# Reordering the end of the first layer of a two-layer perceiver: weight splits, denominators, token gather, expert batches and weight reloads

## Chip, cores and metric

One Trainium2 chip, one NeuronCore. The metric is the device time of one launch in microseconds. The profile is one execution recorded by the hardware profiler; its times run from the first instruction. PE is TensorE, PEld its weight loads, DVE VectorE, ACT ScalarE, POOL GpSimd, SP the engine that issues most DMAs.

## The reference, cut to what matters

128 latent tokens x of width 256 pass through two layers. In each they attend to a context of 12544 rows of width 192, then to each other, then go through a mixture of experts; every step adds to x.

```
x = x + L0_xattn(layernorm(x), ctx)      # 8 heads of 64, softmax over 12544 rows
x = x + L0_attn(layernorm(x))            # 16 heads of 16, banded mask
x = x + L0_ffn(layernorm(x))             # shared expert + 16 experts, top 2, at most 20 tokens each
x = x + L1_xattn(layernorm(x), ctx)      # 16 heads of 16
x = x + L1_attn(layernorm(x))            # linear attention, gelu MLP
x = x + L1_ffn(layernorm(x))             # 8 experts, each takes its 32 best tokens
```

In `L0_ffn` an expert is `silu(h @ wg) * (h @ wu) @ wd` with an inner width of 352, padded to 384. A row of softmax in `L0_xattn` is divided by its denominator, the sum of its exponentials over all 12544 rows; there are 128 x 8 of them.

## The kernel before

**The two passes.** The context comes in 49 groups of two tiles of 128 rows. For each layer the kernel goes over it twice. The first pass finds, for each query and head, a maximum over the rows in two halves (`maxima`, L1377; the accumulators are first cleared by `clear_maxima`, L1317). The second pass (`second0` for layer 0, L892 on PE, L1462 on DVE) recomputes the scores at higher precision, exponentiates them on ACT (L528) and multiplies them with the values (`products`, L856). On the way DVE splits each raw group into high and low parts (`split`, L1420) and adds the exponentials into a running sum (`sum_lanes`, L1446), 128 lanes by 8 heads by 128 queries. PE takes groups in fours of tiles: `front` of two groups (values and scores), then `back` of four tiles (products); in the first round only three, L882.

**What DVE does for layer 1 in the second pass.** After the loop comes the sum of the tile before the last, then the negated constants (L1474), a wait for the layer-1 projection weights `wx1`, which POOL loads (L433, issued once the semaphore `shift` is there), the split of the key weights (`key_parts`, L1348), after the last value matmul the split of the value weights (L1341 to L1346), and then the last sum (L1481).

**Denominators.** PE sums the lanes with `ones` as weights, L969: eight matmuls that leave the sum on 64 rows each. DVE takes four reciprocals of 128x128 (L1535) and multiplies the attention result with them (L1536). Each of the four products releases an output projection on PE.

**The router and the shared expert.** After the layer-0 self-attention PE computes the router and the shared expert's gate and up products; DVE picks two experts for each token. Order on DVE: hidden product of the shared expert (L1609), one-hot matrix of tokens to slots (L1612), gates (L1615), one copy of the gathered tokens (L1618). Order on PE: shared down products (L1053), gather of the tokens by the one-hot (two matmuls through `mm`, L679), four transposes of the gates (L1062).

**The 16 experts** run in four batches of four, each on 32 columns of the array: `up0` (gate and up products, L1065), silu on ACT (L635), hidden product on DVE (`hidden0`, L1622), `turn0` (transposes, L1079) and a copy (`turned0`, L1629), `down0` (L1089), a copy (`keep_out0`, L1635), `spread0` (back to tokens, L1101). The order of the calls is written out on PE (L1108 to L1124) and on DVE (L1641 to L1661). Between the batches DVE also clears accumulators and sets constant rows for layer 1 (L1653 to L1656).

**Expert weights.** The shared expert is e = 0, the others 1 to 16, one block of 128 x 2304 f32 (1152 KB) each: 1536 columns of gate and up, 768 of down. There are 12 places for them (L170). POOL issues the loads in its own order, each behind the semaphore that says its place is free (L435 to L453), and then splits the first groups of layer 1. The last five blocks take places that are used a second time. PE waits for a block in `weights0`. Before the last batch stand 20 warming matmuls (`keep_warm(20, 2)`, L1119; the helper is L667).

```
place0 = [(e % len(places), e // len(places) + 1) for e in range(E0 + 1)]
pool.wait_ge(sem("down_s"), 1)     # shared expert done with place 0
load0(12)
pool.wait_ge(sem("down0"), 1)      # first batch done with places 1 to 4
for e in range(13, E0 + 1):
    load0(e)
```

## Time and profile before

| | us |
|---|---|
| median of 3 runs | 1167.53 (1166.42 to 1168.45) |
| profiled execution, its own time | 1163.65 |
| span of the profile | 1161.9 |
| first pass of layer 0 ends, second begins | about 118 to 125 |
| second pass of layer 0 | 125 to 559 |
| denominators, self-attention, experts | 559 to 640 |
| layer 1 | 640 to 1162 |

The chain of work that ended last goes back from the last instruction, at each step to what released it. A row of it or of the timeline gives start, duration, engine and what was done; in the timeline a bracket gives the idle time of the engine before the row and who ended it. `x16` counts instructions; a matmul in f32 is recorded as two. The granted clock (PEclk) is a share of TensorE's full 2.4 GHz.

### The profile page before, as it was taken

The page shows a single profiled execution, that of the slowest core. Times are in us where ns is not written, and L with a number is a line of the kernel's source. Part 1 is how long each engine was busy: PE and PEld are TensorE (multiplying, and loading weights), DVE is VectorE, ACT ScalarE, POOL GpSimd, SP SyncE. Part 2 cuts the span into 40 slices and gives each one's busy share as a digit, 9 for nine tenths or more (in the row PEclk, how much of TensorE's full clock was granted, in tenths as well). Part 3 has the DMA queues.
Part 4 walks back from the last instruction along what each step waited for, and adds up shares of the span by engine and source line. Part 5 has one row for each costly group of instructions (what it writes and reads, how often), then busy time and mean ns, then how long its engine had stood idle before and what let it go on. Part 6 is the DMA issues. An engine that isn't in the chain of part 4 may idle for free.

```text
span 1161.9 us, 28721 instructions
## 1 busy us (share of the span) xinstructions
PE 1116.8 (96%) x10032; PEld 929.0 (80%) x10032; DVE 666.5 (57%) x1133; ACT 662.6 (57%) x1097; POOL 217.2 (19%) x312
## 2 busy tenths in 40 slices
PE   6999899999999999999887999999999999999998
PEld 5788688888888888888764888888887888888874
DVE  5999644444444444444754788888886344444443
ACT  1888334343343343343221588878888989999420
POOL 0000100000000000000002577777760120000310
PEclk8999999999999999999999999999999999999999
DMA  3444610010111011100544577677666886555370
GB/s 137 131 143 130 269 67 27 28 36 27 27 28 35 27 27 34 29 27 27 204 164 173 170 227 237 223 229 228 223 226 207 300 312 215 198 197 188 139 305 6
DMA packets 63258, 163.42 MB, mean 141 GB/s; under 512 B 6848, under 2 KB 8320, under 8 KB 57536
## 3 DMA queue, kind: packets, MB, share of 16 engines
q1 hardware_dynamic: 54592, 119.06, 32.0%
q0 software_dynamic: 8640, 44.00, 10.0%
q8 instruction: 18, 0.29, 0.1%
q14 instruction: 8, 0.07, 0.0%
HBM read 124.21 MB, written 38.80 MB: 140 GB/s over the span
## 4 chain that ended last, share of the span: by engine, by line
PE 82%; DVE 9%; issue 6%; DMA 2%; ACT 1%; DVEq 1%; ACTq 0%; SPq 0%
PE ps L679 54%; PE ps L929 8%; PE ps L863 7%; PE ps L714 2%; PE ps L667 2%; DVE wide L1386 1%; DMA q_le<-k_mem 1%; DVE wide L1391 1%; PE ps L725 1%; PE ps L729 1%; PE ps L726 1%; PE ps L727 1%; PE ps L728 1%; PE ps L1074 1%; PE ps L1237 1%
## 5 line engine op out<-in xcount | busy, mean ns | idle before, releaser
L1454 DVE TENSOR_TENSOR wide<-wide,probs 128x1024 f32<-128x1024 f32 x97 | 118.8, 1225 | 237.5 <-ACT probs L528 237.5
L1386 DVE TENSOR_TENSOR wide<-ps,wide 128x512 f32<-128x512 f32 (+1 forms) x196 | 187.6, 957 | 28.7 <-PE ps L679 24.2
L513 ACT CAST wide<-ps 128x512 bf16<-128x512 f32 x294 | 161.9, 586 | 30.6 <-PE ps L679 25.6
L679 PE MATMUL ps<-q_ha,t_ha 128*128 128x512 f32 x392 | 156.1, 398 | 4.1 <-DVE q_le L1314 3.4
L528 ACT ACTIVATE probs<-ps 128x512 f32<-128x512 f32 x196 | 114.7, 599 | 79.3 <-PE ps L679 79.3
L538 ACT ACTIVATE probs<-ps 128x1024 f32<-128x1024 f32 x132 | 128.0, 1026 | 18.2 <-PE ps L679 16.2
L1391 DVE TENSOR_TENSOR wide<-wide 128x512 bf16<-128x512 bf16 (+1 forms) x196 | 109.1, 557 | 13.8 <-ACT wide L513 3.5
L679 PE MATMUL ps<-q_ab,q_hk 128*128 128x512 f32 x392 | 107.3, 394 | 1.4 <-DVE q_ab L1326 1.3
L679 PEld LDWEIGHTS ps<-q_ha,t_ha 128*128 128x128 f32 x392 | 74.8, 191 | 22.3 <-DVE q_le L1314 3.9
L523 ACT COPY weights_q<-ps 128x512 f32<-128x512 f32 x48 | 28.1, 586 | 106.0 <-PE ps L863 90.0
L1442 DVE COPY v_sb<-wide 128x256 f32<-128x256 f32 x98 | 28.6, 294 | 100.2 <-PE ps L929 99.6
L409 POOL DMA_DIRECT2D weights_q<-ex_in x3 | 1.6, 527 | 429.4 <-PE ps L863 429.4
L679 PE MATMUL ps<-q_hk,t_e 65*128 65x512 f32 x196 | 78.3, 400 | 0.0
L679 PE MATMUL ps<-q_le,t_e 65*128 65x512 f32 x196 | 77.2, 394 | 0.0
L679 PE MATMUL ps<-q_ab,t_ha 128*128 128x512 f32 x196 | 77.2, 394 | 0.0
L679 PE MATMUL ps<-q_ha,t_la 128*128 128x512 f32 x196 | 77.0, 393 | 0.0
L523 ACT COPY v_sb<-ps 128x512 f32<-128x512 f32 x50 | 29.3, 587 | 82.9 <-PE ps L679 82.9
L679 PE MATMUL ps<-q_ab,t_b 128*128 128x512 f32 x196 | 76.4, 390 | 0.0
L679 PEld LDWEIGHTS ps<-q_ab,q_hk 128*128 128x128 f32 x392 | 67.0, 189 | 11.6 <-DVE q_ab L1326 1.7
L929 PE MATMUL ps<-probs,v_sb 128*32 128x128 f32 x2112 | 71.5, 276 | 1.2 <-DVE v_sb L1442 1.2
L679 PE MATMUL ps<-wv_ha,t_ha 128*128 128x512 f32 (+1 forms) x196 | 68.9, 352 | 2.4 <-DVE t_b L1432 2.4
L679 PE MATMUL ps<-wv_hb,t_b 128*128 128x512 f32 (+1 forms) x196 | 66.5, 339 | 0.0
(394 smaller groups left out, 2416.8 us busy)
## 6 DMA issues: line engine op xcount, KB each, us to landing
raw<-ctx_in SPq DMA_DIRECT2D x147, 256.0 KB, 2.7
k_mem<-q_hk SPq DMA_DIRECT2D x49, 512.0 KB, 3.0
v_mem<-probs SPq DMA_DIRECT2D x49, 256.0 KB, 3.4
wide<-v_mem SPq DMA_DIRECT2D x49, 256.0 KB, 4.0
ring<-ex_in POOLq DMA_DIRECT2D x8, 1152.0 KB, 11.3
q_le<-k_mem SPq DMA_DIRECT2D x17, 512.0 KB, 4.5
q_ab<-k_mem SPq DMA_DIRECT2D x16, 512.0 KB, 4.0
q_hk<-k_mem SPq DMA_DIRECT2D x16, 512.0 KB, 4.1
```

What stands on the lines that cost most here:

```text
L513: act.copy(half16[:, c:c + 512], ps[:, back_bank(layer, q) + u, :]).then_inc(sem(f"half{layer}"), 1)
L523: act.copy(v_keep[GT * slot + j], ps[:, v_bank[j], :]).then_inc(sem("v_sb0"), 1)
L528: act.activation(e_keep[GT * slot + j][:, u * 512:(u + 1) * 512], ps[:, s_bank[j][u], :], ACT.Exp).then_inc(sem("exp0"), 1)
L538: act.activation(e_half[m % 6], ps[:, bank:bank + 2, :].rearrange("p b n -> p (b n)"), ACT.Exp).then_inc(sem("exp1"), 1)
L667: pe.matmul(ps[:, bank, 0:P], ident, ident, start=True, stop=True)
L679: return pe.matmul(o, l, r, start=(k == 0), stop=(k == n - 1), **more)
L863: last = pe.matmul(ps[64 * (k % 2):64 * (k % 2) + 64, 4, (h // 2) * P:(h // 2 + 1) * P], v_keep[GT * slot + j][:, h * 64:(h + 1) * 64], e_ ...
L929: last = pe.matmul(ps[32 * k:32 * k + 32, 4, u * P:(u + 1) * P], v_sb[j][:, h * 32:(h + 1) * 32], e_half[m % 6][:, at:at + P], start=(star ...
L1386: dve.tensor_tensor(r, ps[:, b:b + half // 512, :].rearrange("p b n -> p (b n)"), r, ALU.max)\
L1391: dve.tensor_tensor(run16, half16[:, q * half:(q + 1) * half], run16, ALU.max)\
L1442: dve.tensor_copy(v_sb[j][:].rearrange("p (h w) -> p h w", w=32)[:, :, 0:16], v_in[slot][:, j * D:(j + 1) * D].rearrange("p (h d) -> p h d ...
L1454: dve.tensor_tensor(run[:, 0:1024], run[:, 0:1024], e, ALU.add).then_inc(sem("lsum"), 1)
```

## The change

- `key_parts` and the negated constants go from the end of DVE's second pass to its start, behind the split of group 1 and ahead of the first two lane sums. The value parts go ahead of the last two sums.
- The denominators become eight matmuls with the lanes as weights and one column of `ones`, so they stand in eight columns of PSUM. DVE takes one reciprocal of 128x8 and copies the attention result to SBUF; PE then spreads the reciprocals with eight matmuls against the identity, and DVE multiplies as before.
- The gather goes ahead of the shared expert's down products on PE, the one-hot and gates ahead of its hidden product on DVE. The tokens are copied in two halves.
- The expert batches overlap on PE: the up products of the next batch precede turn and down of the one before. The 20 warming matmuls go. On DVE the memsets of layer 1 come together, with the addition of xn, behind the second batch's output copy.
- Places 5 to 11 are given to other experts, so that the loads go out in the order in which the batches use them. The reloads for e = 13 to 16 go out in two parts, gate and up behind `up0`, down behind `down0`.
- `clear_maxima` goes; the first tile of a first pass is copied instead.

```diff
-        place0 = [(e % len(places), e // len(places) + 1) for e in range(E0 + 1)]
+        first0 = (0, 1, 2, 3, 4, 9, 10, 11, 5, 6, 7, 8)
+        place0 = [(first0[e % len(places)], e // len(places) + 1) for e in range(E0 + 1)]
...
             place, loads = place0[e]
+            if e >= 13:
+                loads += 1
...
+            def load0_part(e, part):
+                pool.dma_start(places[place0[e][0]][:, part], ex0_in[e][:, part]).then_inc(sem(place_sem(e)[0]), 16)
...
             pool.wait_ge(sem("pv0"), 2 * TILES)
-            for e in range(9, 12):
+            for e in range(5, 8):
                 load0(e)
             pool.wait_ge(sem("x_done"), 1)
             load0(4)
-            load0(5)
+            load0(8)
...
             pool.wait_ge(sem("down_s"), 1)
             load0(12)
+            pool.wait_ge(sem("up0"), 1)
+            for e in range(13, E0 + 1):
+                load0_part(e, slice(0, 4 * F0T * P))
             pool.wait_ge(sem("down0"), 1)
             for e in range(13, E0 + 1):
-                load0(e)
+                load0_part(e, slice(4 * F0T * P, W0))
...
             for h in range(8):
-                last = pe.matmul(ps[64 * (h % 2):64 * (h % 2) + 64, h // 2, 0:P], ones[:],
-                                 run[:, h * P:(h + 1) * P], start=True, stop=True, skip_group_check=True)
-                if h % 2 == 1:
-                    last.then_inc(sem("den_psum"), 1)
-            keep_warm(4, 7)
+                last = pe.matmul(ps[:, 0, h:h + 1], run[:, h * P:(h + 1) * P], ones[:, 0:1],
+                                 start=True, stop=True, skip_group_check=True)
+            last.then_inc(sem("den_psum"), 1)
+            keep_warm(2, 7)
+            pe.wait_ge(sem("den"), 1)
+            for h in range(8):
+                last = pe.matmul(ps[64 * (h % 2):64 * (h % 2) + 64, 1, (h // 2) * P:(h // 2 + 1) * P],
+                                 sm[:, h:h + 1].to_broadcast([P, 64]), ident, start=True, stop=True, skip_group_check=True)
+            last.then_inc(sem("den_psum"), 1)
+            keep_warm(2, 7)
...
+            pe.wait_ge(sem("one_hot"), 1)
+            for k in range(DK):
+                mm(ps[:, 4 + k, :], xn[:, k * P:(k + 1) * P], hot0, 0, 1).then_inc(sem("gathered"), 1)
             pe.wait_ge(sem("hid0"), 1)
...
-            pe.wait_ge(sem("one_hot"), 1)
-            for k in range(DK):
-                last = mm(ps[:, 4 + k, :], xn[:, k * P:(k + 1) * P], hot0, 0, 1)
-            last.then_inc(sem("gathered"), 1)
...
+                        if b == 0 and i == 0:
+                            pe.wait_ge(sem("tokens"), k + 1)
...
             up0(0)
+            up0(1)
             turn0(0)
             down0(0)
-            up0(1)
+            up0(2)
             turn0(1)
+            down0(1)
             spread0(0)
-            down0(1)
-            up0(2)
-            spread0(1)
+            up0(3)
             turn0(2)
             down0(2)
-            keep_warm(20, 2)
-            up0(3)
-            spread0(2)
+            spread0(1)
             turn0(3)
             down0(3)
+            spread0(2)
             spread0(3)
...
-                    body0(0, 0, True)
+                    split(1, 1, True)
+                    link(dve.tensor_scalar(minus[:], ident, -1.0, None, ALU.mult))
+                    link(dve.tensor_scalar(future[:], cst[:, CONST["causal"]:CONST["causal"] + P], -1.0, None, ALU.mult))
+                    dve.wait_ge(sem("xq1_loaded"), 16)
+                    key_parts()
+                    for j in range(GT):
+                        sum_lanes(j, j, 0, j == 0)
                     body0(1, 1, True)
...
-                    sum_lanes(TILES - 2, 0, 0, False)
...
                     value_los(D, wx1[:, XQ1["wva"]:XQ1["wva"] + D], wx1[:, XQ1["wvb"]:XQ1["wvb"] + D])
-                    sum_lanes(TILES - 1, 1, 0, False)
+                    for j in range(GT):
+                        sum_lanes(TILES - GT + j, j, 0, False)
...
+            dve.wait_ge(sem("den_psum"), 1)
+            dve.reciprocal(sm[:, 0:8], ps[:, 0, 0:8]).then_inc(sem("den"), 1)
+            dve.tensor_copy(probs[:, 0:512], ps[:, 4, :]).then_inc(sem("den"), 1)
...
-                link(dve.reciprocal(probs[:, bs], ps[:, b, 0:P]))
-                dve.tensor_tensor(qt[:, bs], ps[:, 4, bs], probs[:, bs], ALU.mult).then_inc(sem("ot"), 1)
+                dve.tensor_tensor(qt[:, bs], ps[:, 1, bs], probs[:, bs], ALU.mult).then_inc(sem("ot"), 1)
...
             hidden0(0)
             turned0(0)
+            hidden0(1)
             keep_out0(0)
-            hidden0(1)
             turned0(1)
+            hidden0(2)
             keep_out0(1)
```

## Rows read from the trace of the kernel before

**Rows 1.** The page's chain that ended last: shares of the span by engine.
```profile
PE 82%; DVE 9%; issue 6%; DMA 2%; ACT 1%; DVEq 1%; ACTq 0%; SPq 0%
```
**Rows 2.** The chain in order of time: start us, us, engine, tile, line, count.
```profile
141.53 14.10 PE ps L679 x60
...
555.54 0.31 DVE wk_ha L1353
...
559.40 0.30 DVE wv_ha L1341
...
560.97 1.24 DVE wide L1454
...
562.80 0.97 DVE probs L1535
...
567.71 0.71 PE ps L679 x2
...
607.15 2.83 PE ps L1074 x32
...
612.34 1.50 PE ps L1096 x24
...
626.86 4.66 PE ps L667 x40
...
635.50 0.56 PE ps L1086 x3
```
**Rows 3.** Timeline of POOL and DVE at the start of the second pass.
```profile
126.97 0.55 POOL L433 DMA_DIRECT2D wx<-xq_in  x1
...
128.99 0.69 DVE L1451 COPY wide<-probs 128x1024 f32<-128x1024 f32 x1 [1.70 <-ACT probs L528]
...
133.62 0.28 DVE L1427 CAST t_ha<-raw 128x256 fp32r<-128x256 f32 x1
...
134.77 0.42 DVE L1432 TENSOR_TENSOR t_b<-raw,t_b 64x256 fp32r<-64x256 f32 x1
```
**Rows 4.** DMA issues: KB each, us to landing; the second row from 600 to 640.
```profile
wx<-xq_in POOLq DMA_DIRECT2D x1, 1666.0 KB, 9.3
...
wa<-ex_in POOLq DMA_DIRECT2D x1, 1152.0 KB, 14.2
...
probs<-ex_in POOLq DMA_DIRECT2D x1, 1152.0 KB, 5.4
```
**Rows 5.** Timeline of PE: two rows behind a pause.
```profile
124.60 0.50 PE L679 MATMUL ps<-wv_ha,t_ha 128*128 128x512 f32 x1 [2.41 <-DVE t_b L1432]
...
600.97 2.93 PE L1053 MATMUL ps<-ring,qt 128*128 128x256 f32 x6 [2.08 <-DVE qt L1609]
```
**Rows 6.** Windows: PE, PEld, DVE, ACT, POOL busy; granted clock, DMA share, GB/s.
```profile
125.00:126.00 1.00, 1.00 (x6) 0.83 (x5) 0.97 (x3) 0.00 (x0) 0.00 (x0) 1.00 0.17 49
...
601.00:604.00 3.00, 3.00 (x7) 2.46 (x8) 1.90 (x3) 0.00 (x0) 0.00 (x0) 0.50 0.00 0
...
616.00:628.00 12.00, 9.30 (x108) 4.79 (x101) 4.48 (x8) 0.98 (x2) 6.66 (x11) 1.00 0.96 402
```
**Rows 7.** Timeline of PE, ACT and PEld at the end of the second pass.
```profile
553.99 0.39 PE L679 MATMUL ps<-wv_lb,t_b 128*128 128x512 f32 x1
...
556.72 0.60 ACT L528 ACTIVATE probs<-ps 128x512 f32<-128x512 f32 x1 [0.50 <-PE ps L679]
...
557.54 1.92 PE L863 MATMUL ps<-probs,v_sb 128*64 128x128 f32 x32
...
562.25 0.85 PEld L969 LDWEIGHTS ps<-wide,ones 128*64 128x64 f32 x16 [3.03 <-DVE wide L1454]
```
**Rows 8.** Timeline of POOL and DVE in the expert batches.
```profile
614.17 1.56 POOL L409 DMA_DIRECT2D ring<-ex_in  x3 [9.44 <-PE ps L1096]
...
632.60 1.76 DVE L1656 MEMSET q_ha<- 32x2048 f32 x1 [0.48 <-DVE q_le L1655]
...
639.60 0.42 DVE L1663 TENSOR_TENSOR x<-ps,x 128x256 f32<-128x256 f32 x1 [0.53 <-PE ps L1104]
```

More of the change, by code:

```diff
@@ L1105, in spread0 @@
                           skip_group_check=True).then_inc(sem("spread0"), 1)
-            pe.wait_ge(sem("tokens"), 1)
             up0(0)
+            up0(1)
             turn0(0)
             down0(0)
-            up0(1)
+            up0(2)
             turn0(1)
+            down0(1)
             spread0(0)
-            down0(1)
-            up0(2)
-            spread0(1)
+            up0(3)
             turn0(2)
             down0(2)
-            keep_warm(20, 2)
-            up0(3)
-            spread0(2)
+            spread0(1)
             turn0(3)
             down0(3)
+            spread0(2)
             spread0(3)
@@ L1250, in _ @@
             keep_warm(3, 6)
-            pe.wait_ge(sem("tokens"), 2)
+            pe.wait_ge(sem("tokens"), 3)
             up1(0)
@@ L1315, in fold @@
                        .then_inc(sem("q_chunk"), 1)
-            def clear_maxima(layer, which=(0, 1)):
-                half = HEADS[layer] * 64
-                for w in which:
-                    link(dve.memset((run[:, 0:half], half16[:, 2048:2048 + half])[w], LOWEST))
             def queries1():
@@ L1385, in maxima @@
                         b = front_bank(layer, q)
-                        dve.tensor_tensor(r, ps[:, b:b + half // 512, :].rearrange("p b n -> p (b n)"), r, ALU.max)\
-                           .then_inc(sem(f"front{layer}"), 1)
+                        scores = ps[:, b:b + half // 512, :].rearrange("p b n -> p (b n)")
+                        if first and slot == 0 and j == 0:
+                            dve.tensor_copy(r, scores).then_inc(sem(f"front{layer}"), 1)
+                        else:
+                            dve.tensor_tensor(r, scores, r, ALU.max).then_inc(sem(f"front{layer}"), 1)
                         dve.wait_ge(sem(f"half{layer}"), (t + 1) * UNITS1[layer])
@@ L1390, in maxima @@
                             dve.wait_ge(sem(f"run{layer}"), t)
-                        dve.tensor_tensor(run16, half16[:, q * half:(q + 1) * half], run16, ALU.max)\
-                           .then_inc(sem(f"run{layer}"), 1)
+                        scores = half16[:, q * half:(q + 1) * half]
+                        if first and slot == 0 and j == 0:
+                            dve.tensor_copy(run16, scores).then_inc(sem(f"run{layer}"), 1)
+                        else:
+                            dve.tensor_tensor(run16, scores, run16, ALU.max).then_inc(sem(f"run{layer}"), 1)
                 groups(dve, maxima)
@@ L1616, in _ @@
                .then_inc(sem("gates"), 1)
-            dve.wait_ge(sem("gathered"), 1)
-            dve.tensor_copy(tokens0, ps[:, 4:6, :].rearrange("p b n -> p (b n)")).then_inc(sem("tokens"), 1)
+            dve.wait_ge(sem("silu"), 1)
+            dve.tensor_tensor(qt[:, 0:F0T * P], ps[:, 1, 0:F0T * P], silu0[0], ALU.mult).then_inc(sem("hid0"), 1)
+            for k in range(DK):
+                dve.wait_ge(sem("gathered"), k + 1)
+                dve.tensor_copy(tokens0[:, k * 512:(k + 1) * 512], ps[:, 4 + k, :]).then_inc(sem("tokens"), 1)
             dve.wait_ge(sem("gates_t"), 1)
@@ L1656, in _ @@
             link(dve.memset(q_ha[96:P, :].bitcast(F32), 0.0))
+            link(dve.tensor_tensor(x[:], x[:], xn[:], ALU.add))
+            turned0(2)
             hidden0(3)
+            keep_out0(2)
             turned0(3)
-            clear_maxima(1, (1,))
             keep_out0(3)
-            link(dve.tensor_tensor(x[:], x[:], xn[:], ALU.add))
             dve.wait_ge(sem("spread0"), 4)
@@ L1741, in _ @@
                .then_inc(sem("gates"), 1)
[L1742 removed]
+            dve.wait_ge(sem("gathered"), 3)
             dve.tensor_copy(qt[:], ps[:, 4, :]).then_inc(sem("tokens"), 1)
```

22 lines of the change are left out of this document (5 added, 17 removed).

## Prediction

> **What bounds the kernel now.** I read the page first: TensorE carries 82% of the chain of work that ended last [rows 1]. Both passes over the context are streams of matmuls without a pause, so time can be won only where the chain leaves them. The chain in order of time shows such a place between 553 and 640, the end of the first layer, where VectorE, ScalarE and TensorE follow each other one piece at a time [rows 2]. The change lies there, but it also puts work into the start of the second pass, where TensorE goes from block to block without idling (141.53 in [rows 2]). So I read four places in the order of the program, each for the wait that ends last. All times are on the clock of the profile of before.
>
> **The sum's own run.** The profiled execution took 1163.65 us for a span of 1161.9. The median of the three runs, 1167.53, is 3.9 above it. The sum is made on the profile and carried over to the median.
>
> **1. Weight splits moved to the start of the second pass.** There VectorE splits group 1 and then waits for the layer-1 weights. GpSimd issues their load at 126.97 [rows 3], and it lands 9.3 later [rows 4], so the wait ends at 136.3. The key parts follow: 555.54 to 559.40 in the old place, 3.86 [rows 2], so they end at 140.2. Queued behind them are the first two lane sums (0.69 as a copy, started at 128.99 before [rows 3], and 1.24 as in [rows 2]) and the split of group 2 (133.62 to 135.19, 1.57 [rows 3]). That split now ends near 143.7. TensorE wants it at 141.53 [rows 2], so it stands for **2.2 us**, and as nothing later in the pass pauses, this isn't won back. Bounds: 0 if the load lands 2.2 earlier, 3.1 if it lands 0.9 later.
> A pause can also lower TensorE's clock. One of 2.1 before 600.97 was followed by a granted clock of 0.50, which is 1.2 of 2.4 GHz; one of 2.4 before 124.60 was followed by 1.00 [rows 5, 6]. The low stretch went from 600.9 to 604.2, so a fall costs half of some 3.4, 1.7. The two nearest pauses disagree, so I take the middle: **0.85** (0 to 1.7).
>
> **2. End of the second pass and denominators.** Before, the last lane sum stood behind ten key-part and four value-part instructions. It started at 560.97 [rows 2] and released the first denominator matmul at 562.25, though the products had ended at 559.46 [rows 7]. Now only the value parts are left, 559.40 to 560.97, 1.57 [rows 2]. They may start when the last value matmul ends, at 554.4 [rows 7]; then one sum of 1.24 to 557.2, then the last one, behind the last exponential at 557.3, to 558.6. So now the products end last, and the denominators start at about 559.3 with no pause in front.
> Before, it took 6.17 from 562.25 to the end of the last output projection at 568.42: four reciprocals of 128x128 at up to 0.97 in a row with four multiplications [rows 2]. Now: eight matmuls of one column. Their price is that of their weight loads: 128x128 matmuls ran at 0.117 each (4.66 for 40 [rows 2]), so 16 instructions take 1.87, plus 0.27 until the result can be read (0.71 for the last two projection instructions, of which 0.43 are columns [rows 2]). One reciprocal of 8 columns, 0.2, an estimate between 0.97 for 128 and nothing. Eight matmuls with 64 columns of weights, 0.85 for 16 instructions [rows 7], plus 0.27. The new copy of 128x512 lies beside them; it would have to exceed 1.1 to count, and 128x1024 took 0.69 [rows 3]. The first multiplication, 0.30; then four projections at 0.43 on TensorE, with the other multiplications beside them, and 0.27. With three hand-overs of 0.04, 5.85. End near 565.1 instead of 568.42: **3.3 won**. Bounds: 2.4 if the one-column matmuls take half as long again, 4.3 if their weight loads overlap down to the 0.85.
>
> **3. Gather ahead of the shared expert.** VectorE now does the one-hot before the hidden product and has it at 601.8. But TensorE, which started the shared expert at 600.97 [rows 5], now starts only then. Its work is the same: 3.4 at full clock for three matmuls down, two gathers and four transposes, and 1.2 to 1.7 more at half clock. It ends about 606.5. Before, the expert products started at 607.15 [rows 2], behind one copy of all tokens; the copy in halves is hidden beside the shared expert. So 0.65 is won (0.2 to 1.9, the latter if the clock stays up); it goes into the next step's start.
>
> **4. Experts.** Before, each batch ran alone: up products 2.6, activation and hidden product 1.2, turn and copy 1.2, down 1.5, and 4.66 of warming matmuls stood ahead of the last batch [rows 2]. In the new order the up products of the next batch cover the activation, and TensorE could begin the last batch 13.25 after 606.5, at 619.75 (three times 2.6, two times 1.2 and 1.3, one 0.45). What is late then is the **weights**. The reloads of 13 to 16 took from the first issue, 614.17 [rows 8], to the last landing, 14.2 after the last issue at 615.72 [rows 4]: 15.75 in all. The queue ran at 402 GB/s from 616 to 628 [rows 6]. So the DMA engines bind, and the issue time decides. Now the gate and up parts go out when the first up products are done, 2.85 after their start [rows 2], at 609.35. The down parts follow at 614.7, while the queue is still full. The shared slot's reload moves from 604.2 to about 606 and takes 0.4 of that queue. The last batch waits for all eight parts: 609.35 + 15.75 + 0.4 = **625.5**. TensorE stands for 5.7, so I let its clock fall, half of 3.4 again, and take 4.35 for the up products, to 629.85. Then what was put behind them: turn 0.6, copy 0.6, down 1.5, spread 0.45, and from the last turn on what it was before, 635.50 [rows 2] to 640.02 [rows 8], less 0.1: 7.6 together. End at 637.45 instead of 640.02: **2.55 won**, step 3 included. Bounds: 0.9 (weights 1.2 later, clock low 0.5 longer) and 5.6 (rival A).
> The memsets, 6.85 on VectorE to 634.36 [rows 8], move to 620.5 to 627.4 and lie beside the wait; without it they would be next. Four more DMA issues cost GpSimd 2.1; its splits for layer 1 are queued behind them, would end near 623 and are wanted at 639. The maxima no longer cleared at the start cost nothing before: VectorE idled there. Their first use becomes a copy of the same width.
> The loads of 1152 KB flow without a gap [rows 6]. The Trainium skill, "DMA: Bandwidth & Descriptors", section "Rules for kernel authors", asks for 1 MiB or more per DMA, which speaks against parts of 768 and 384 KB. With the page's fixed 2.0 us for each, in series, the eight would take 26.8 and the run some 1175, an estimate from that page; the loads in a row of this trace show no such share.
>
> **Sum:** 3.3 + 2.55 - 2.2 - 0.85 = 2.8 won. 1163.65 becomes 1160.85 in a profiled run, and the median 1167.53 becomes **1164.7**. Its own range, from the bounds that can fall together: 1162.1 to 1167.1.
>
> **Rivals.**
> **A. The weights don't bind** (8%). They would have to be there at 619.75, 10.4 after their issue. Then the memsets end last, at 627.4, and the tail ends at 634.4: 5.6 won in place of 2.55, 1161.6. Against it: 4.72 MB at 402 GB/s are 11.7.
> **B. The early wait is hidden** (8%), because the layer-1 weights land earlier. Then 3.05 comes back: 1161.6. Against it: the same issue in the same queue, 9.3 [rows 4].
> **C. The new denominators are no quicker** (6%), if a one-column or broadcast matmul costs far more than its weight load. Without the 3.3 the run is 0.5 slower: 1168.0, no change.
> **D. Slower: the parts don't overlap** (8%). One 1152-KB load alone took 5.4 to land [rows 4], of which 2.9 are bytes at 402 GB/s. If the other 2.5 stood between the parts, eight would take 31.7, the last batch would start at 641.5, and the run would take 1181. It decides from 0.65 per part on, 5.2 in all. For it: smaller transfers. Against it: four loads took 15.75, not four times 5.4.
>
> **How the numbers follow.** The forecast has 70%. A measurement of this kernel can tell some 0.2%, 2.3 us, from no change; the 2.8 is just over it, so of the 70 some 42 lie beyond, 27 within and 1 on the other side. With A and B faster, C the same and D slower: 0.58, 0.33, 0.09. The range 1161.4 to 1168.1 takes in A, B, C and the forecast and leaves out D.
>
> **What would show it.** TensorE idle for about 2.2 ahead of the third group of the second pass, behind VectorE's split; the denominator matmuls right behind the last product; the last batch's first weight load held by a DMA for over 4, with a clock of 0.50 behind it and the memsets beside it. I am wrong if the second pass has no pause, if no DMA is waited for, or if the parts move well below 402 GB/s.

## The result, and the profile after

The changed kernel takes **1162.15 us** (median of 5 runs, 1160.70 to 1163.06). The kernel before, run beside it, takes 1167.46 (5 runs, 1165.98 to 1168.45). The ratio is 0.9952, with a 95% interval of 0.9941 to 0.9963: 5.3 us faster. The forecast was 1164.7, faster, in a range of 1161.4 to 1168.1.

The profiled execution of after took 1160.70 (span 1158.9), that of before 1163.65 (span 1161.9). So the two profiles differ by 3.0 only, and the medians by 5.3. The profile of before lies below all 24 runs of it beside the first experiments (1163.74 to 1171.66, median 1167.23). What differs between profiles of nearly the same program is above all at which pauses TensorE's granted clock falls to 0.50 (below). Such a fall shows as a stretch of 3.5 to 4 us at half clock and costs 1.7 where TensorE binds. The mean granted clock of every run is on record as well: 0.992 and 0.994 in these two profiles, but 0.9894 on average over the 24 runs of before, and 0.986 to 0.988 in the other four of after. Both profiles are thus of runs with few falls.

First the timeline of after, at the four places of the prediction, cut (start, duration, engine, line, operation; in brackets the idle time before it and what ended it):

```profile
136.57 0.29 DVE L1358 CAST wk_ha<-wx 128x256 fp32r<-128x256 f32 x1 [8.46 <-DMA wx<-xq_in]
...
143.53 0.42 DVE L1443 TENSOR_TENSOR t_b<-raw,t_b 64x256 fp32r<-64x256 f32 x1
144.09 0.79 PE L687 MATMUL ps<-wv_ha,t_ha 128*128 128x512 f32 x1 [2.26 <-DVE t_b L1443]
...
558.60 0.29 DVE L1346 CAST wv_ha<-wx 128x256 fp32r<-128x256 f32 x1 [4.61 <-PE ps L687]
560.17 2.60 DVE L1465 TENSOR_TENSOR wide<-wide,probs 128x1024 f32<-128x1024 f32 x2
563.57 1.95 PE L977 MATMUL ps<-ones,wide 128*128 128x1 f32 x16
565.62 0.21 DVE L1546 RECIPROCAL sm<-ps 128x8 f32<-128x8 f32 x1 [2.85 <-PE ps L977]
567.21 0.88 DVE L1552 TENSOR_TENSOR qt<-ps,probs 128x128 f32<-128x128 f32 x4 [0.82 <-PE ps L983]
569.59 0.42 DVE L1527 TENSOR_TENSOR ya<-ps,wa 128x256 f32<-128x256 f32 x1 [1.49 <-PE ps L687]
570.51 0.43 DVE L1281 BATCH_NORM_STATS2 stat<-x 128x6 f32<-128x256 f32 x1
...
602.99 1.98 PE L687 MATMUL ps<-probs,xn 128*128 128x512 f32 x4 [2.94 <-DVE probs L1627]
606.63 0.52 PE L1088 MATMUL ps<-ring,wide 128*32 128x384 f32 x3
609.75 1.57 POOL L414 DMA_DIRECT2D ring<-ex_in  x3 [2.65 <-PE ps L1088]
614.96 1.61 POOL L414 DMA_DIRECT2D ring<-ex_in  x3 [3.12 <-PE ps L1110]
625.27 0.86 PE L1088 MATMUL ps<-ring,wide 128*32 128x384 f32 x3 [4.80 <-DMA wa<-ex_in]
625.58 1.76 DVE L1669 MEMSET q_ha<- 32x2048 f32 x1 [0.49 <-DVE q_le L1668]
636.74 0.42 DVE L1677 TENSOR_TENSOR x<-ps,x 128x256 f32<-128x256 f32 x1 [0.79 <-PE ps L1118]
637.20 0.43 DVE L1281 BATCH_NORM_STATS2 stat<-x 128x6 f32<-128x256 f32 x1
```

And the windows of after at these places (stretch, length, busy time of PE, PEld, DVE, ACT and POOL with instructions, granted clock, DMA share, GB/s):

```profile
143.50:147.50 4.00, 3.41 (x9) 2.70 (x10) 3.82 (x8) 0.59 (x1) 0.00 (x0) 0.57 0.98 400
564.50:568.00 3.50, 3.50 (x36) 3.17 (x36) 1.55 (x6) 0.00 (x0) 1.02 (x2) 1.00 0.80 271
602.50:606.50 4.00, 3.51 (x14) 2.32 (x14) 2.98 (x5) 0.00 (x0) 0.00 (x0) 1.00 0.00 0
612.00:623.00 11.00, 7.17 (x89) 3.24 (x88) 4.83 (x10) 0.98 (x2) 7.60 (x13) 1.00 1.01 415
625.00:629.00 4.00, 3.73 (x28) 1.46 (x32) 2.29 (x3) 0.00 (x0) 0.00 (x0) 0.57 0.00 1
```

The same two layernorms, the one behind the attention and the one behind the experts, in the timeline of before:

```profile
569.37 0.43 DVE L1269 BATCH_NORM_STATS2 stat<-x 128x6 f32<-128x256 f32 x1
...
640.06 0.43 DVE L1269 BATCH_NORM_STATS2 stat<-x 128x6 f32<-128x256 f32 x1
```

How to read them, against the rows of before:

- **Start of the second pass.** VectorE waits for the layer-1 weights until 136.57, its split of group 2 ends at 143.95, and TensorE has stood for 2.26 when it starts group 2. In before it went on there without idling [rows 2]. Behind the pause the clock is at 0.50 (the 4-us window shows 0.57).
- **End of the pass.** The value splits now follow the last value matmul directly, at 558.60, and the first norm reads its input at 570.51, 11.91 later. Before, the last value matmul ended at 554.4 [rows 7] and the norm began at 569.37: 14.97. So 3.06 is won. The denominators start at 563.57 without a pause ahead of them, where before TensorE's weight loads stood for 3.03 [rows 7].
- **Gather.** From that norm to the first expert product it takes 36.12, before 37.78 (607.15 [rows 2] less 569.37): 1.66 won. The clock stayed up behind the wait of 2.94; before it fell behind one of 2.08 [rows 5, 6].
- **Experts.** From the first product, 606.63, to the next norm, at 637.20, it is 30.57; before 32.91 (607.15 to 640.06). The reloads' parts go out at 609.75 and 614.96, their queue runs at 415 GB/s from 612 to 623 [for before see rows 6], and the last batch waits 4.80 for them. The memsets end at 627.34 beside it.

Together: -3.9 (pause 2.26 and 1.63 of half clock), -0.27 (the pass starts later), +3.06, +1.66, +2.34, and 0.14 behind it give 3.0, the difference of the spans.

### The profile page after: what moved, and what is told of

Read it like the earlier page. It is cut to its first block, busy times and chain, and to the rows that moved or that the text cites. A ratio compares the mean times of both kernels' runs of the same rounds, so it can differ in the third digit from the quotient of the medians.

```text
span 1158.9 us, 28671 instructions
## 1 busy us (share of the span) xinstructions
PE 1114.2 (96%) x10008; PEld 926.7 (80%) x10008; DVE 660.4 (57%) x1128; ACT 662.8 (57%) x1097; POOL 222.0 (19%) x316
## 3 DMA queue, kind: packets, MB, share of 16 engines
HBM read 124.21 MB, written 38.80 MB: 141 GB/s over the span
## 4 chain that ended last, share of the span: by engine, by line
PE 88%; DVE 6%; DMA 3%; issue 1%; ACT 1%; POOL 0%; DVEq 0%; SPq 0%; ACTq 0%; POOLq 0%
PE ps L687 61%; PE ps L937 8%; PE ps L871 7%; PE ps L722 2%; PE ps L675 1%; DMA q_le<-k_mem 1%; PE ps L733 1%; PE ps L737 1%; PE ps L734 1%; PE ps L735 1%; PE ps L736 1%; PE ps L1088 1%; DMA wx<-xq_in 1%; DMA wa<-ex_in 1%; PE ps L1249 1%
## 5 line engine op out<-in xcount | busy, mean ns | idle before, releaser
L1395 DVE TENSOR_TENSOR wide<-ps,wide 128x512 f32<-128x512 f32 (+1 forms) x194 | 185.2, 954 | 28.4 <-PE ps L687 23.8
```

What stands on the lines that cost most here:

```text
L1395: dve.tensor_tensor(r, scores, r, ALU.max).then_inc(sem(f"front{layer}"), 1)
```

## Experiments

The theory, T1 in the expectations: the early wait costs a pause and a fall of the clock; the gain at the end of the pass is that of the key splits which no longer stand there, with next to nothing from the eight columns; the issue time of the reloads sets the last batch. Each kernel ran beside the kernel before; where a difference from the changed kernel is given, it is that of medians. The experiments ran in three series on two chips (1 to 4; then 5, 7, 8 and the 36 of 6; then the 18 of 6, 9 and 10), and the changed kernel ran in none of them. The kernel before took 1167.23, 1168.22 and 1168.42 there, and 1167.46 beside the changed kernel. So a difference of about 1 between kernels of different series tells nothing, and where the intervals of the ratios overlap, two kernels are not told apart. The profiles of all kernels in one table (us on each profile's clock; "pause" is TensorE's idle time ahead of group 2, "first norm" the layernorm behind the attention; falls are the stretches at half clock from 120 to 640, one number for each, x2 where two follow each other):

| kernel | pause | first norm | first expert product | norm behind experts | falls at |
|---|---|---|---|---|---|
| before | 0 | 569.37 | 607.15 | 640.06 | 563, 600.5 |
| changed | 2.26 | 570.51 | 606.63 | 637.20 | 143.5, 625 |
| splits later | 0 | 567.80 | 606.51 | 637.50 | 124, 598.5 x2, 622.5 x2 |
| old denominators | 0.88 | 569.33 | 607.14 | 637.58 | 125, 602.5, 623 x2 |
| whole reloads | 0.90 | 570.71 | 609.88 | 645.52 | 124.5, 565, 602.5 x2, 626 x3 |
| splits alone | 0 | 570.27 | 608.17 | 641.09 | 124.5 x2, 602.5 |
| wait filled, 36 | 0.94 | 570.75 | 609.87 | 642.00 | 124.5, 564.5, 602.5 x2 |
| old gather | 0.80 | 570.21 | 607.16 | 637.68 | 124, 564.5, 602, 626 |
| wait filled, 18 | 0 | 569.10 | 606.84 | 635.93 | 123.5 x2, 601 |
| two waits | 0.85 | 570.07 | 607.62 | 637.39 | 124, 564.5, 602, 629 |
| two waits, memsets | 0.98 | 569.99 | 609.07 | 634.92 | 123.5, 564, 601.5 x2 |
| gather wait filled | 0.75 | 570.74 | 606.85 | 638.07 | 124.5, 565, 623 x2 |
| all but gather fill | 0 | 567.93 | 606.73 | 632.57 | 124.5, 599 x2 |
| all | 0 | 568.39 | 604.50 | 630.57 | 125 |

**1. Splits later.** The changed kernel, with its weight splits two groups further on, when the weights have long been there.

```diff
-                    split(1, 1, True)
+                    body0(0, 0, True)
+                    body0(1, 1, True)
...
                     key_parts()
-                    for j in range(GT):
-                        sum_lanes(j, j, 0, j == 0)
-                    body0(1, 1, True)
```

> The changed kernel, with the negated constants, the wait for the layer-1 weights and the key parts put behind the first four lane sums instead of the first split. My theory: the pause of 2.3 us ahead of the third group and the half-clock stretch behind it (1.6 more in the changed kernel's profile) go, and nothing takes their place, since the next split would then end near 146.7 and TensorE wants it near 148.6. The run is 2.3 to 3.9 us faster than the changed kernel, so 7.6 to 9.2 us faster than the kernel before. Rival: the key parts, 4.4 us of VectorE, only move the pause one group on; then it is 0 to 1 us faster than the changed kernel.

1161.3 (1156.72 to 1164.66), ratio 0.9944 [0.992, 0.9968]: 5.9 faster than before, only 0.85 ahead of the changed kernel, and the intervals overlap. In the profile the pause is gone and the first norm comes at 567.80 instead of 570.51. But the clock fell twice running at the gather and twice at the last batch, and from the first norm to the norm behind the experts it takes 69.70 instead of 66.69, which takes all of it back. The mean granted clock of the seven runs, 0.9867 against 0.9884 for the changed kernel, points the same way. So the stage agrees with T1 and the total does not; the rival's 0 to 1 came, but without its mechanism, as no pause appears one group on.

**2. Old denominators** (four 128x128 reciprocals, eight matmuls with `ones` as weights), all else as changed.

```diff
-            dve.reciprocal(sm[:, 0:8], ps[:, 0, 0:8]).then_inc(sem("den"), 1)
...
             for b in range(4):
+                dve.wait_ge(sem("den_psum"), b + 1)
+                link(dve.reciprocal(probs[:, bs], ps[:, b, 0:P]))
```

> The changed kernel with the denominators as before: ones as weights, four reciprocals of 128x128. My theory: the 3.1 us won between the last product and the output projection come from the weight splits that no longer stand ahead of the last lane sum, and the eight columns give only 0.2 to 0.3 (6.17 us from the first denominator matmul to the projection's end before, 5.93 now), so it is within 0.5 us of the changed kernel. Rival: the eight columns carry the gain; then it is about 3 us slower than the changed kernel, about 2 us faster than the kernel before.

1161.52 (1159.76 to 1163.27), ratio 0.9946 [0.9928, 0.9964]: within 0.6 of the changed kernel. The timeline of its VectorE and of its last projection on TensorE:

```profile
557.39 0.29 DVE L1341 CAST wv_ha<-wx 128x256 fp32r<-128x256 f32 x1 [4.60 <-PE ps L687]
...
562.77 0.96 DVE L1543 RECIPROCAL probs<-ps 128x128 f32<-128x128 f32 x1 [1.21 <-PE ps L977]
...
567.68 0.70 PE L687 MATMUL ps<-wa,qt 128*128 128x256 f32 x2 [0.49 <-DVE qt L1544]
...
569.33 0.43 DVE L1276 BATCH_NORM_STATS2 stat<-x 128x6 f32<-128x256 f32 x1
```

From the first value split to the norm it takes 11.94; with the eight columns 11.91. The four long reciprocals alternate with multiplications and projections, while the new way pays two trips to TensorE (2.85 and 0.82 of waiting in the rows of after). The 3.06 come from the splits alone: experiment 4, which moves only these, has 11.94 as well. The fall that before had at 563 is no part of it: from the first weight load of the denominators to the end of the last projection before took 6.17, this kernel, at full clock, 6.22 (562.16 to 568.38).

**3. Whole reloads**, issued when the first down products are done, as before.

```diff
-            pool.wait_ge(sem("up0"), 1)
-            for e in range(13, E0 + 1):
-                load0_part(e, slice(0, 4 * F0T * P))
             pool.wait_ge(sem("down0"), 1)
             for e in range(13, E0 + 1):
-                load0_part(e, slice(4 * F0T * P, W0))
+                load0(e)
```

> The changed kernel with the reloads of experts 13 to 16 in one piece each, issued behind the first down products as before. My theory: the DMA engines bind the last batch, so the issue time decides; it moves from 609.75 to 614.96, the weights land some 5.2 to 5.6 us later and the run is that much slower than the changed kernel, about as slow as the kernel before. Rival 1, the order of the calls is what won and the weights only wait because they may: 0 to 1 us slower. Rival 2, small parts cost: then whole blocks get part of the delay back and it is 2 to 4 us slower.

1169.13 (1166.12 to 1171.80), ratio 1.0012 [1.0, 1.0025]: 7.0 slower than the changed kernel, and no gain left over before. Its timeline:

```profile
618.21 1.57 POOL L409 DMA_DIRECT2D ring<-ex_in  x3 [7.87 <-PE ps L1105]
...
633.80 0.86 PE L1083 MATMUL ps<-ring,wide 128*32 128x384 f32 x3 [10.09 <-DMA wa<-ex_in]
```

From the first issue to the start of the last batch it is 15.59; in after 15.52 (609.75 to 625.27). Four loads or eight parts take the same, so only the issue time counts. With the next up products leading, the first down products end later: the loads go out 8.33 behind the first expert product here, 7.02 in before. From that product to the norm it takes 35.64, against 32.91 in before, so in this profile the order is a loss without the early parts. The 7.0 is above the expected 5.2 to 5.6; three stretches at half clock from 626 to 637 belong to the wait of 10.

**4. Splits alone**: the kernel before, with only the weight splits moved to the pass's start.

```diff
+                    split(1, 1, True)
...
+                    key_parts()
+                    for j in range(GT):
+                        sum_lanes(j, j, 0, j == 0)
+                    body0(1, 1, True)
```

> The kernel before with one part of the change alone: the key parts behind the first split, the value parts ahead of the last two sums. My theory: 2.8 us are won at the end of the pass (the denominators start at the end of the products) and 2.3 to 3.9 lost at its start, so it is between 0.5 us faster and 1.1 us slower than the kernel before: no difference that can be told. TensorE idles about 2.3 us ahead of the third group. Rival, the early wait is hidden in other runs than the profiled one: 2.8 us faster.

1164.74 (1163.53 to 1165.86), ratio 0.9978 [0.9969, 0.9988]: 2.5 faster. T1 expected next to no gain; the rival was nearer. Two rows of its VectorE at the end of the pass (11.94 apart, see experiment 2):

```profile
558.33 0.30 DVE L1341 CAST wv_ha<-wx 128x256 fp32r<-128x256 f32 x1 [4.60 <-PE ps L679]
...
570.27 0.43 DVE L1269 BATCH_NORM_STATS2 stat<-x 128x6 f32<-128x256 f32 x1
```

At the start of the pass the pause of 2.41 that every kernel has there [rows 5] was followed by two stretches at half clock, 124.5 to 132. TensorE comes to group 2 that much later, and VectorE's wait for the weights is hidden. The step's own price thus depends on what the clock did 20 us earlier: 3.9 where it stayed up (after), 0.75 to 0.98 where it fell once (seven profiles), nothing where it fell twice (this one, and the wait filled with 18). That most runs are like this one is not shown: this profile took 1165.48, longer than that of before. But the gain is not one of fewer falls, as the mean granted clock of its 12 runs is that of the 24 runs of before, 0.9894.

**5. Old gather**: shared expert first, gather behind it; the copy of the tokens in halves stays.

```diff
-            pe.wait_ge(sem("one_hot"), 1)
-            for k in range(DK):
-                mm(ps[:, 4 + k, :], xn[:, k * P:(k + 1) * P], hot0, 0, 1).then_inc(sem("gathered"), 1)
             pe.wait_ge(sem("hid0"), 1)
...
             last.then_inc(sem("down_s"), 1)
+            pe.wait_ge(sem("one_hot"), 1)
+            for k in range(DK):
+                mm(ps[:, 4 + k, :], xn[:, k * P:(k + 1) * P], hot0, 0, 1).then_inc(sem("gathered"), 1)
```

> The changed kernel with the gather of the tokens and the hidden product of the shared expert put back into the old order on TensorE and VectorE (shared expert first, gather behind it, one-hot behind the hidden product); the copy in halves stays. T1 (the gather ahead of the shared expert is worth what the first expert products start earlier, 1.58 in the profile, 0.65 in the prediction): the first up products start 0.6 to 1.6 later, the reloads are issued as much later, the last batch waits for them as before and ends as much later: 0.6 to 1.6 slower than the changed kernel, 1162.8 to 1163.8 by its median. Rival (the 1.58 was a clock fall ahead of the gather in the kernel before that the changed kernel's profile did not have): within 0.4 of the changed kernel.

1161.63 (1160.29 to 1162.83), ratio 0.9948 [0.9931, 0.9964]: not told apart from the changed kernel, so the rival holds. From norm to first expert product it takes 36.95 with one fall. In before it was 37.78, also with one fall, and the order is the same: 0.83 is that of the copy in halves. The new order takes 36.12 without a fall (after), 37.55 to 37.81 with one (three profiles) and 38.71 to 39.17 with two (five). With one fall each, then, the new order is 0.6 to 0.9 slower than the old one. It makes TensorE wait 2.94 instead of 2.08, and of the nine profiles in which nothing fills that wait, only that of after shows no fall behind it.

One more stretch of this profile is worth a look, at the denominators (timeline, then windows):

```profile
556.77 0.29 DVE L1346 CAST wv_ha<-wx 128x256 fp32r<-128x256 f32 x1 [4.61 <-PE ps L687]
...
565.85 0.89 DVE L1552 TENSOR_TENSOR qt<-ps,probs 128x128 f32<-128x128 f32 x4 [1.29 <-PE ps L983]
569.29 0.42 DVE L1527 TENSOR_TENSOR ya<-ps,wa 128x256 f32<-128x256 f32 x1 [2.56 <-PE ps L687]
```

```profile
124.00:128.00 4.00, 3.49 (x9) 2.76 (x10) 3.59 (x10) 0.59 (x1) 1.77 (x4) 0.57 0.35 92
564.50:568.00 3.50, 3.50 (x23) 2.90 (x19) 0.95 (x5) 0.00 (x0) 0.00 (x0) 0.52 1.01 427
```

From first value split to norm it is 13.44 (556.77 to 570.21), 1.5 more than in after, with the clock at 0.50 right on the new chain. Six of the eleven profiles with the new denominators have this fall, and all six take 13.44; the other five take 11.90 or 11.91. Neither of the two profiles with the old denominators behind early splits has it. The six are just those with the splits early and a pause of 0.75 to 0.98. Whether the early splits bring the fall on was not tested.

**6. The last batch's wait filled**, with warming matmuls (36 of them, then 18).

```diff
             spread0(0)
+            keep_warm(18, 0)
             up0(3)
```

> The changed kernel with 36 warming matmuls of 128x128 put into the 4.8-us wait of the last expert batch for its weights (0.117 each, 4.2 in all), nothing else. T1 (the wait itself is set by the landing of the weights, and what follows it at half clock, 4.38 for up products that took 2.9 in the batches ahead, is a clock fall that the idle time brings about): TensorE leaves the wait at the same time as before and the last up products take 2.8 to 3.0; 1.5 to 1.7 faster than the changed kernel (1160.5 by its median of 1162.15), 3.2 if the fall after the wait is two stretches in most runs. Rival (the fall comes in any case, by what lies further back): the clock after the wait is 0.50 again, and the time is the changed kernel's within 0.6.

> The changed kernel with 18 warming matmuls of 128x128 in the last batch's wait: one of them shows as two instructions of 0.115, so 4.15 of the 4.8 are filled (36 of them had filled 8.2 and held the up products 3.2 longer than the weights did). T1: TensorE leaves the wait when the weights land, at a granted clock of 1.00, and the up products take 2.9 instead of 4.38: 0.8 to 1.7 faster than the changed kernel by its median of 1162.15, 1160.4 to 1161.4. Rival (the fall is only shifted, as the first expert products and the gather fall instead): within 0.5.

36: 1165.47 (1163.86 to 1166.67), ratio 0.9976 [0.9966, 0.9986], 3.3 slower than the changed kernel, where T1 expected 1.5 to 1.7 faster. One warming matmul shows as two instructions, so 36 of them ran for 8.2 us instead of 4.2, and the up products began at 631.68, some 3.2 after the weights had landed (612.99, the first issue, plus 15.5). The run tells only that the clock stayed at 1.00 behind it.

18: 1163.98 (1162.93 to 1166.21), ratio 0.9964 [0.995, 0.9978]: 1.8 slower by the medians, with intervals that just overlap, where T1 expected 0.8 to 1.7 faster. In the stage T1 holds: TensorE waits 0.91 more, the clock stays at 1.00, and the experts take 29.09 instead of 30.57. In the profile the loss lies in the third pass, the first one of layer 1, in which the two kernels do not differ. The clock is not the reason: its mean is 0.9889 over the 12 runs, 0.9884 in the changed kernel. Between 650 and 860 GpSimd's splits differ. The groups of lines of after, then of this kernel (line, operation, count, busy time, mean ns of one, idle time before):

```profile
L428 POOL TENSOR_TENSOR t_la<-raw,t_ha 128x256 fp32r<-128x256 f32 x45 | 52.9, 1175 | 3.5
L431 POOL TENSOR_TENSOR t_b<-raw,t_b 64x256 fp32r<-64x256 f32 x45 | 33.2, 738 | 3.5
L426 POOL TENSOR_TENSOR t_b<-raw,ones 128x256 fp32r<-128x256 f32 x46 | 28.0, 609 | 0.0
```

```profile
L431 POOL TENSOR_TENSOR t_b<-raw,t_b 64x256 fp32r<-64x256 f32 x45 | 52.1, 1158 | 3.5
L426 POOL TENSOR_TENSOR t_b<-raw,ones 128x256 fp32r<-128x256 f32 x44 | 47.9, 1089 | 0.0
L428 POOL TENSOR_TENSOR t_la<-raw,t_ha 128x256 fp32r<-128x256 f32 x45 | 33.6, 747 | 3.5
```

In after one of the five splits per group is stretched (L428, 1175), in this run two others are (L431, L426). The timeline of this run shows with what they collide:

```profile
701.54 1.11 DVE L1404 TENSOR_TENSOR wide<-wide 128x1024 bf16<-128x1024 bf16 x1
702.02 1.11 POOL L426 TENSOR_TENSOR t_b<-raw,ones 128x256 fp32r<-128x256 f32 x1
```

VectorE's addition takes 0.69 on average in after, where it starts just ahead of the stretched split (701.87 and 701.95), and here 1.11. The sum of the five splits goes from 3.74 to 4.23 per group, and with the gaps between them GpSimd becomes as slow as the pass: its wait for TensorE falls from 36.2 to nothing that the groups show, and TensorE's first matmul behind this pass comes 2.7 later (874.35, 238.4 after the norm; 872.89 in after, 235.7). The Trainium skill, "SBUF — State Buffer", section "Who interferes with whom", says that a VectorE instruction with two SBUF inputs contends with a GpSimd instruction that reads SBUF, through a read interface that both share; the rows agree. That this decided all 12 runs is argued from one profile, not shown; the other 13 profiles have the pattern of after. A fall at 874.5 took another 1.7 in this one.

**7. Two waits.** The up products of the last batch wait for their own parts alone, the down products for theirs.

```diff
-                load0_part(e, slice(0, 4 * F0T * P))
+                load0_part(e, slice(0, 4 * F0T * P), "la_loaded")
...
+                if e >= 13:
+                    pe.wait_ge(sem("la_loaded"), 80)
...
+                        if b == 3 and m == 0:
+                            pe.wait_ge(sem(place_sem(13 + c)[0]), place_sem(13 + c)[1])
```

> The changed kernel with one wait made two: the last batch's up products wait for the gate and up parts of the four reloads alone, and the down products for the down parts. The memsets of VectorE stay where they are. T1 (the up products need only the parts issued at 609.75 to 611.84, landed by about 620; the down parts cost 5 of wait for nothing): the up products start at 620.3 to 620.8 instead of 625.3 and are done by 624; then the memsets on VectorE, which end at 627.4 to 627.8 as before, are what the turn of the third batch waits for: its copy comes at 627.9 instead of 630.2, 2.3 to 2.5 won, plus up to 1.7 of a clock fall less or more: 1158.0 to 1160.0 by the median of 1162.15. Rival (all parts share the queue's 16 engines and land near 625 together): up products still start at 624.5 or later and the time stays within 0.6.

1161.45 (1159.73 to 1162.46), ratio 0.9945 [0.9928, 0.9962]: 0.7 faster than the changed kernel, which the intervals do not tell apart, where T1 expected 2.2 to 4.1. Its timeline:

```profile
622.49 0.52 PE L1089 MATMUL ps<-ring,wide 128*32 128x384 f32 x3 [1.03 <-DMA wa<-ex_in]
...
628.84 0.56 DVE L1653 COPY wlb<-ps 128x384 f32<-128x384 f32 x1
629.45 0.64 PE L1113 MATMUL ps<-probs,wlb 128*32 128x256 f32 x1 [3.69 <-DVE wlb L1653]
```

The wait for weights is down to 1.03. The memsets take its place, as expected: they hold the turn's copy until 628.84, TensorE stands for 3.69, and its clock falls behind that.

**8. Two waits, memsets spread out** over VectorE's gaps between the copies.

```diff
             keep_out0(1)
-            for q in (q_la, q_b):
-                dve.memset(q[CB:P, 0:512].bitcast(F32), 0.0)
-                dve.memset(q[0:CB, 512:1024].bitcast(F32), 0.0)
             link(dve.memset(q_le[96:P, :].bitcast(F32), 1.0))
-            link(dve.memset(q_ha[96:P, :].bitcast(F32), 0.0))
...
             turned0(3)
+            link(dve.memset(q_ha[96:P, :].bitcast(F32), 0.0))
             keep_out0(3)
```

> As the kernel with two waits, and the six memsets of VectorE spread out: one large and two small ones behind the second batch's copy, one small behind the last hidden product, the other large one beside the last down products, one small at the end. T1: nothing on VectorE holds the turn of the third batch any more; up products from 620.5 to 623.6, turn, copy, down to 626.2, the last batch to 629 and the end of the experts near 631.5 to 632.5 instead of 636.7: 4.2 to 6.5 faster than the changed kernel by its median, 1155.6 to 1158.0. Rival (the down parts, landed at 625.1, or the copies of VectorE bind at once): 2.5 or less beyond the kernel with two waits alone is not won, and TensorE waits ahead of the last down products for a DMA.

1160.34 (1156.52 to 1161.51), ratio 0.9927 [0.9907, 0.9948]: 1.8 faster than the changed kernel, with intervals that just overlap, and below the expected 4.2 to 6.5. The stage itself does what T1 says: 25.85 from first product to norm instead of 30.57, 4.7 less, of which up to 1.7 is the fall that after has there. In the profile 2.96 of it are gone ahead of the stage (two falls at the gather: 39.08 there, 36.12 in after), and a fall at 871 took 1.7 more.

**9. Gather wait filled.** The changed kernel with 10 warming matmuls ahead of the gather.

```diff
                       start=True, stop=True).then_inc(sem("rank"), 1)
+            keep_warm(10)
             pe.wait_ge(sem("one_hot"), 1)
```

> The changed kernel with 10 warming matmuls (20 instructions, 2.35) in the 2.94 that TensorE waits for the one-hot ahead of the gather, nothing else. T1 (the wait ahead of the gather lowers the clock in most runs: of the seven profiles with the new order one shows no half-clock stretch from 601 to 610, three show one and three show two, 1.9 us lost by the mean): no stretch at half clock there, first expert products at 606.5 to 606.8 in the profile; 1.2 to 2.2 faster than the changed kernel by its median, 1160.0 to 1161.0. Rival (the fall comes later instead, in the last batch's wait, which is then longer since the reloads' landing decides): the landing moves with the first products, so this can take at most the fall in that wait, 1.7: within 0.5.

1162.15 (1159.91 to 1164.58), ratio 0.9951 [0.9933, 0.9968]: no gain, the rival's case. The fall behind the gather is gone (clock 1.00 from 600 to 607; norm to first product 36.11), but the last batch's wait of 4.94 now brings two stretches at half clock, 623 to 630, the first of them mostly inside the wait. That costs this profile only 0.65 from the first expert product to the norm (31.22). That falls come elsewhere instead is borne out by the mean granted clock of the seven runs, 0.9877, no higher than the 0.9884 of the changed kernel.

**10. Everything together**: two waits, spread memsets and later splits, first without, then with the filled gather wait.

> Two waits, memsets spread out, and the weight splits put back behind the second pass's last group as far as the first part of the change had moved them (its order elsewhere kept). T1 (the early wait costs the medians about 0.9, as the kernel with late splits alone showed): 0.4 to 1.5 faster than the kernel with two waits and spread memsets, 1158.8 to 1159.9. Rival (with the experts shorter the late splits bind again): 0.5 or more slower than it.

> As the one before, with the 10 warming matmuls ahead of the gather as well. T1 (the gains add, since each is a stretch of its own on the chain): 1.2 to 2.2 faster than the one before, 1156.8 to 1158.5; against the kernel before the change 9 to 11 us. Rival (the fall moves on to the next pause): within 0.5 of the one before.

Without: 1158.32 (1156.15 to 1159.89), ratio 0.9917 [0.9898, 0.9937], 2.0 faster than with early splits, which ran in another series; the intervals overlap widely, so the expected 0.4 to 1.5 is neither met nor missed. With: **1154.24** (1152.59 to 1155.08), ratio 0.9880 [0.986, 0.9901], 4.1 more, twice what was expected, and 14.2 faster than the kernel before beside it. The two ran in one series, and each run with the filled wait is faster than each without. It is a gain in clock: the mean granted clock goes from 0.9882 to 0.9922, and 0.0040 of 1155 are 4.6. Its timeline:

```profile
600.86 1.98 PE L685 MATMUL ps<-probs,xn 128*128 128x512 f32 x4 [0.61 <-DVE probs L1629]
604.50 0.52 PE L1090 MATMUL ps<-ring,wide 128*32 128x384 f32 x3
...
619.59 0.52 PE L1090 MATMUL ps<-ring,wide 128*32 128x384 f32 x3 [1.25 <-DMA wa<-ex_in]
623.50 0.40 PE L1114 MATMUL ps<-probs,wlb 128*32 128x256 f32 x1 [0.65 <-DVE wlb L1652]
```

From 129 to 1128 this profile has no stretch at half clock. From norm to first expert product it takes 36.11, against 38.80 without, 2.7 less. With a later long wait left in place the same filling gained nothing (9).

## Why the prediction held, and where its steps missed

The sign and the range held, the steps only in part. The gain in the median, 5.3, was nearly twice the forecast. The difference of the profiles came out at 3.0 for a forecast of 2.8, but that closeness is in part luck, as it came out of terms that missed in both directions.

- **Step 1, early wait, 2.2 forecast: 2.26 in the profile.** The clock's part was put at the middle, 0.85, and was 1.63 there. What the step did not see is that both hang on the clock at the pass's start: with one fall there the pause shrinks to 0.75 to 0.98, with two it is gone (experiment 4). So over many runs the step probably costs less than the profile says; the medians give 0.85 (experiment 1) and 2.0 (experiment 10), both within their noise. Rival B's outcome, the wait hidden, occurs, by a later TensorE and not by an earlier landing.
- **Step 2, 3.3 forecast: 3.06.** The larger part held: the denominators start right behind the last product, and some 2.95 (562.25 to 559.3) of the 3.3 were to come from there. The smaller part failed. The chain of the denominators was forecast at 5.85 (its terms add up to 5.87) for 6.17; measured from value split to norm, new and old are 11.91 and 11.94, so the eight columns win nothing, and where the clock falls on them they lose 1.5 (experiment 5). Rival C, denominators no quicker, is what happened; its price, the whole 3.3, was not, as the splits bring nearly all of it.
- **Step 3, 0.65 forecast: 1.66 in the profile.** 0.83 of it is the copy in halves; the rest is a fall that this run did not have behind the gather, the case of the prediction's upper bound of 1.9. With one fall, as the 0.65 assumed, the step as a whole is worth between nothing and 0.2 (37.55 to 37.81, against 37.78 in before), as the new order costs what the halves win. Over the medians the order is worth nothing that can be told (experiment 5).
- **Step 4.** Issue at 609.35 forecast, 609.75 measured; down parts 614.7 and 614.96; start of the last batch 625.5 and 625.27; wait 5.7 and 4.80; up products at half clock as forecast, 4.35 and 4.38 us. Steps 3 and 4 together were 2.55 in the forecast and 4.0 in the profile, mostly by step 3. Rival A needed the weights at 619.75 and did not come. Rival D, parts that don't overlap, did not either: the eight parts took 15.4 from the first issue to the last landing (616.55 plus 8.58), at 415 GB/s. The Trainium skill, "DMA: Bandwidth & Descriptors", section "Anatomy of one DMA — SWDGE (gpsimd) path", gives a DMA a fixed cost of some 2.0; the estimate from it, with that cost in series, was 26.8. The measurement decides: parts of 768 and 384 KB queued behind one another lost nothing here.
- **From profile to median.** The prediction subtracted the profile's 2.8 from the median. The median gained 5.3. The profile of before had two falls from 120 to 640, and most profiles with the new order had four or more. The clocks of all runs say that this pair is no fair sample: the profile of before had 0.992 where its runs average 0.9894, and the usual run of after has no higher clock, 0.986 to 0.988. So the 5.3 is no gain in clock. Which step gives a usual run the 2.3 that the two profiles do not show stays open, since where each run's falls lie is known for the profiled ones only.

## What to carry to other kernels

Look for what a merged wait really needs: here up products that waited for the down weights, and the memsets behind that wait, cost up to 4.7 in the stage (one profile each, the fall behind the wait included). Most of that gain came only when the memsets, the next holder, were moved as well. When a step is put ahead of the work that covered it, its price is read at the clock that the runs usually have there, not at one profile's. Filling one wait of TensorE paid 4.1 here once it was the last long one ahead of a long busy stretch; filled alone it won nothing, and the clock fell at the next.

## What was not expected of the hardware

- Pauses of 2.3 to 2.9 us were followed by a granted clock of 0.50 in most profiles and by 1.00 in others, at the same instruction: behind the 2.41 at the start of the second pass the clock fell in every profile but those of before and after; behind the 2.94 ahead of the gather in all unfilled ones but that of after. A stretch cost 1.7, and two could follow each other (124.5 to 132, 3.4).
- VectorE's addition with two SBUF inputs and GpSimd's splits showed one of two patterns over a pass of some 230 us: on average one split in five at 1175 ns (13 of the 14 profiles), or two in five at 1158 and 1089 (one, whose only edit lies ahead of the pass). What brings the second was not found.
